# Two pairs of decay tiles, an earlier place for group 1's normalisation, and two weight sums moved, in a gated-linear-attention and ternary-FFN layer

### What is the reference?

```python
q = x @ Wq;  k = x @ Wk * scaling
gk = log_sigmoid(x @ Wkg1 @ Wkg2 + bkg2) / 16
gkc = cumsum(gk, axis=-2)                       # within chunks of 128 tokens
qd = q * exp(gkc);  A = einsum(qd, k * exp(-gkc))
...                                             # chunked linear attention, layernorm of o
o = silu(g) * o
x = x + layernorm(o @ Wo)                       # x here is the layer's input
def act_quant(x):                               # per token, 8 bits, after a Hadamard transform
    scale = 127 / clip(max(abs(x)), EPS);  return clip(round(x * scale), -128, 127) / scale
def weight_quant(w):                            # ternary
    scale = clip(mean(abs(w)), EPS);  return clip(round(w / scale), -1, 1) * scale
...                                             # gate, up, down with both quantised
x = x + layernorm(ffn(layernorm(x)))
```

### What does the change do?

`e1` and `e3` become two tiles each, used in turn by even and odd heads, and the exponentials of head h wait for the key product of head h-2 instead of h-1. The second chunk of group 1 is added and its statistics taken at step -8 instead of -6, and the first two chunks of group 1 are normalised (`xhat`) at step -1 instead of 0. On TensorE the small matmul that sums the gate weights' scale stands at step -26 instead of ahead of step -28, and VectorE reads it at step -25 instead of -28. One of ScalarE's absolute sums moves from behind the output projection's copy of step -13 to ahead of that of step -12, and so behind step -12's Hadamard copies.

```diff
     Transform(1, 4, 4, 5, lambda t: 2.0, lambda t: 1.7, (32, 4, 4, 3, 2, 4),
-              ([-12, -6, -4, 0], [0, 0, 1, 2], [1, 2, 3, 4])),
+              ([-12, -8, -4, 0], [-1, -1, 1, 2], [1, 2, 3, 4])),
...
-    e1 = AT("e1", [128, 1024], BF16, O_Q1 + 6 * KB)
-    e3 = AT("e3", [128, 1024], BF16, O_Q1 + 8 * KB)
+    e1 = [AT(f"e1_{i}", [128, 1024], BF16, O_Q1 + (6, 12)[i] * KB) for i in range(2)]
+    e3 = [AT(f"e3_{i}", [128, 1024], BF16, O_Q1 + (8, 14)[i] * KB) for i in range(2)]
...
-        weight_sums(0)
         for step in range(WO0 + 4, 0):
+            if step == WO0 + 6:
+                weight_sums(0)
             beside(step)
...
-                                in1=e1[:, half * 512:(half + 1) * 512].rearrange(
+                                in1=e1[h % 2][:, half * 512:(half + 1) * 512].rearrange(
...
-                            in1=e3[:].rearrange("p (c f) -> p c f", c=NCH),
+                            in1=e3[h % 2][:].rearrange("p (c f) -> p c f", c=NCH),
...
-            if step == WO0 + 4:
+            if step == WO0 + 7:
                 weight_scales(0)
...
-            if h >= 1:
-                s.wait_ge(s_ked, h)
+            if h >= 2:
+                s.wait_ge(s_ked, h - 1)
             flat = gkc[:].rearrange("p c f -> p (c f)")
-            own(s.activation(out=e1[:], in_=flat, func=AF.Exp, scale=-1.0 / 16.0))
-            own(s.activation(out=e3[:], in_=flat, func=AF.Exp, scale=1.0 / 16.0, bias=-LN16))
+            own(s.activation(out=e1[h % 2][:], in_=flat, func=AF.Exp, scale=-1.0 / 16.0))
+            own(s.activation(out=e3[h % 2][:], in_=flat, func=AF.Exp, scale=1.0 / 16.0, bias=-LN16))
...
             beside_first(step)
+            if step == -12:
+                sum_some(1)
             wo_copy(int(step >= WO1), step - (WO1 if step >= WO1 else WO0))
-            if step < -12 and step % 2:
+            if step < -13 and step % 2:
                 sum_some(1)
             beside_last(step)
```

### What does the profiler show before the change?

The page is one execution under the profiler, slowest core; times in us unless marked ns, Lnnn a source line. Parts: engine busy times, 40 slices in busy tenths (PEclk is TensorE's granted clock), DMA queues, the critical chain, the costliest instruction groups (busy, mean ns, idle before and its releaser), DMA issues.

```text
span 2343.3 us, 30732 instructions; the slowest of 8 cores (2329.9 to 2343.3 us)
## 1 busy us (share of the span) xinstructions
PE 2169.8 (93%) x10489; PEld 1014.9 (43%) x10648; DVE 1199.2 (51%) x1677; ACT 1267.2 (54%) x1340; POOL 76.9 (3%) x140
## 2 busy tenths in 40 slices
PE   4899989999789799999999999999987899999998
PEld 2444435554344343444444444444432344444443
DVE  4564143555655766444444444426677868660025
ACT  4634564434345578777765555556456854750231
POOL 1000000000000010000000000000000000000000
PEclk9999999999999899999999999999998999999999
DMA  8678798978882399998889999865466546822346
GB/s 284 209 233 254 197 239 237 227 190 226 180 212 86 129 298 302 338 336 313 302 301 317 308 316 317 303 227 201 159 233 231 171 133 220 278 77 72 108 162 216
DMA packets 92342, 535.59 MB, mean 229 GB/s; under 512 B 10845, under 2 KB 11101, under 8 KB 37918
## 3 DMA queue, kind: packets, MB, share of 16 engines
q1 hardware_dynamic: 62574, 441.23, 56.1%
q0 software_dynamic: 13488, 63.02, 12.1%
q10 hardware_dynamic: 16128, 29.37, 4.1%
HBM read 529.48 MB, written 37.75 MB: 242 GB/s over the span
## 4 chain that ended last, share of the span: by engine, by line
PE 70%; DVE 12%; issue 8%; ACT 5%; DMA 4%; DVEq 0%; ACTq 0%; SPq 0%; another core or an unknown queue 0%
PE ps L1016 33%; PE ps L1024 13%; PE ps L965 5%; PE ps L797 4%; PE ps L818 4%; PE ps L902 2%; PE ps L763 2%; DVE P L1473 2%; PE ps L738 2%; DVE P L1396 1%; PE ps L688 1%; DMA wfb<-wgt 1%; DMA wfb<-wut 1%; ACT wfb L1806 1%; DVE P L1399 1%
## 5 line engine op out<-in xcount | busy, mean ns | idle before, releaser
L1016 PE MATMUL ps<-xq,tq 128*128 128x512 bf16 x4009 | 894.7, 382 | 20.3 <-DVE P L1563 6.8
L1016 PEld LDWEIGHTS ps<-xq,tq 128*128 128x128 fp8e4 x4096 | 402.0, 98 | 509.2 <-issue 37.5
L1806 ACT ACTIVATE wfb<-wfb,is_col 128x2048 int8<-128x2048 f32 x192 | 381.7, 1995 | 170.3 <-DMA wfb<-wut 88.6
L1607 ACT ACTIVATE wfb<-wfb 128x2048 f32<-128x2048 f32 x173 | 329.2, 1903 | 142.3 <-DMA wfb<-wdt 50.7
L1024 PE MATMUL ps<-tq,P 128*128 128x512 fp8e4 x1664 | 368.1, 382 | 12.9 <-ACT P L1817 7.4
L1364 DVE TENSOR_SCALAR tq<-wfb 128x2048 fp8e4<-128x2048 int8 x176 | 214.5, 1220 | 154.1 <-PE ps L1024 89.7
L1024 PEld LDWEIGHTS ps<-tq,P 128*128 128x128 bf16 x1664 | 163.3, 98 | 213.7 <-issue 21.3
L1563 DVE SCALAR_TENSOR_TENSOR P<-ps,s,P 128x512 f16<-128x512 f32 x128 | 96.0, 750 | 251.8 <-PE ps L1016 251.6
L1556 DVE TENSOR_TENSOR P<-ps,bc_g 128x512 f16<-128x512 f32 x128 | 88.0, 688 | 147.5 <-PE ps L1016 147.5
L1903 ACT ACTIVATE sig_scr<-P 128x512 f16<-128x512 f16 x128 | 78.5, 622 | 156.2 <-DVE P L1556 156.0
L965 PE MATMUL ps<-P,hi_t 128*128 128x512 f16 x640 | 147.3, 381 | 13.9 <-ACT P L1846 7.7
(11 more groups left out here) (200 smaller groups left out, 1911.4 us busy)
## 6 DMA issues: line engine op xcount, KB each, us to landing
wfb<-wgt SPq DMA_DIRECT2D x128, 1024.0 KB, 8.1
wfb<-wut SPq DMA_DIRECT2D x128, 1024.0 KB, 9.6
wfb<-wdt SPq DMA_DIRECT2D x128, 1024.0 KB, 6.7
tq<-tern_d ACTq DMA_DIRECT2D x64, 256.0 KB, 2.8
tern_gu<-tq POOLq DMA_DIRECT2D x48, 256.0 KB, 7.6
tq<-tern_gu ACTq DMA_DIRECT2D x48, 256.0 KB, 4.1
xin<-x_pre SPq DMA_DIRECT2D x8, 1024.0 KB, 7.8
wk_f<-wk SPq DMA_DIRECT2D x8, 1024.0 KB, 15.7
```

The lines of the kernel that those rows point to most:

```text
L1016: mm = t.matmul(out=ps[k % 4][:, 0:512], lhsT=tq[e.slot][:, j, :], rhs=xq[g][:, j, :], start=(j == 0), stop=(j == 15))
L1607: s.activation(out=w, in_=w, func=AF.Abs, accum_out=scol[:, j.col:j.col + 1]).then_inc(s_wab, 1)
L1806: s.activation(out=w.bitcast(I8T)[:, 0:D], in_=w, func=AF.Copy, scale=is_col[:, m:m + 1]).then_inc(s_wsc, 1)
```

### What were the times without the change?

| what | before |
|---|---|
| time, median of 3 runs | 2344.86 us (2343.82 to 2344.88) |
| profiled execution, its own time | 2344.92 us |
| its span, slowest core | 2343.3 us (cores 2329.9 to 2343.3) |
| TensorE busy | 2169.8 us, 93% |
| VectorE busy | 1199.2 us, 51% |
| ScalarE busy | 1267.2 us, 54% |
| query projection, first to last matmul start | 269.9 to 334.1 us |
| TensorE busy in 270 to 334 us; DMA share | 59.87 us; 0.97 |
| TensorE busy in 740 to 793 us; VectorE busy | 43.84 us; 42.63 us |
| DMA share in 342 to 640 us, and in 860 to 900 us | 0.87, and 0.99 |
| VectorE, sum and statistics of group 1's second chunk | 766.31 to 771.38 us |
| VectorE, columns of group 0's maxima after it | begins 771.85 us |

### What did the forecast say?

It took a loop between ScalarE and VectorE, not TensorE, to limit the query projection. Query projection, weight sums, earlier statistics and earlier normalisation summed as 5 + 2 + 3 + 2 = 12 us: 2333 us, range 2326 to 2341.

### Faster or slower?

New time over old: 0.994, so faster.

The changed kernel took 2330.73 us (median of 4 runs, 2328.67 to 2331.76) beside 2344.34 us for the one before (2343.35 to 2344.88): a ratio of 0.994, 95% interval 0.9928 to 0.9952, 13.6 us less. The profiled execution spans 2329.3 us on its slowest core, core 2 (cores 2310.2 to 2329.3).

A forecast was written before the change was run, and what follows sets the result against it.

The forecast's parts named there:

- 5 us from the query projection: Query projection: with two pairs of tiles exponentials wait only for the scan; 6 us counted, 5 reaching the end.
- 2 us from the two moved weight sums: Output projection: weight sum stops waiting for VectorE, up to 1.6 us; Hadamard matmuls for absolute sum, up to 2.4; together 2.
- 3 us from the earlier statistics: Output projection: second chunk's sum at step -8 leaves the place ahead of group 0's columns, partly filling VectorE waits; 3 us.
- 2 us from the earlier normalisation: Group 1: normalising two chunks at step -1 removes most of the transposes' 5.6 us wait at step 1; 2 us counted.
- The two largest terms: 5 us from the query projection's exponential loop and 3 us from the second chunk's earlier sum in the output projection.
- the case named against it: Weight loads set the pace from 272 us on and the earlier sum delays group 0's maxima: 2345 us; within 0.2%: 0.11.
- The first deduction: Query projection: of 9.4 us TensorE waited, about 1 stays for the last product, loads may take some; 6 us counted.
- The second deduction: Attention stage behind the query projection also waits for weight loads, DMA share 0.87, so 5 of 6 us reach the end.

### Why was the prediction right, and which of its terms were wrong?

The forecast of 2333 us (2326 to 2341) held: 2330.73 us, 0.6% faster. It summed 5 us from the query projection, 2 us from the two moved weight sums, 3 us from the earlier statistics and 2 us from the earlier normalisation. The stretches of the profiles give about 7.6, 2.5, 2.5 and 0 us. The two largest terms were right in their mechanism; that the total came so near is in part luck, since 2 us for the normalisation and up to 1.6 us for the scale matmul, which did not exist, were made up by 2 us of clock and by an absolute sum that was worth more than its share.

The main cause of the gain is the loop between ScalarE and VectorE in the query projection. With a second pair of exponential tiles alone the kernel took 2336.54 us beside 2343.29, 6.8 us less where the whole change gave 13.6. One round of the loop in the kernel before:

```profile
327.74 1.06 ACT L1722 ACTIVATE e<-gkc 128x1024 bf16<-128x1024 f32 x1 [2.44 <-DVE kq L1186]
...
330.90 1.08 ACT L1713 ACTIVATE gkln<-ps 128x512 f16<-128x512 f32 x2
...
332.15 2.29 DVE L1168 TENSOR_TENSOR_SCAN gkc<-rmask,gkln 128x1024 f32<-128x1024 f16 x1 [4.51 <-ACT gkln L1713]
...
334.36 1.26 DVE L1180 TENSOR_TENSOR kq<-ps,e 128x512 bf16<-128x512 f32 x2
335.54 0.68 DVE L1186 TENSOR_TENSOR kq<-kq,e 128x1024 bf16<-128x1024 bf16 x1
336.32 1.06 ACT L1722 ACTIVATE e<-gkc 128x1024 bf16<-128x1024 f32 x1 [2.44 <-DVE kq L1186]
```

The timeline of the changed kernel, ScalarE's exponentials of two neighbouring heads and VectorE's pieces between them:

```profile
323.94 1.06 ACT L1723 ACTIVATE e<-gkc 128x1024 bf16<-128x1024 f32 x1 [0.72 <-DVE gkc L1169]
...
327.11 1.08 ACT L1714 ACTIVATE gkln<-ps 128x512 f16<-128x512 f32 x2
...
328.36 2.29 DVE L1169 TENSOR_TENSOR_SCAN gkc<-rmask,gkln 128x1024 f32<-128x1024 f16 x1 [2.79 <-ACT gkln L1714]
...
330.57 1.26 DVE L1181 TENSOR_TENSOR kq<-ps,e 128x512 bf16<-128x512 f32 x2
330.80 1.06 ACT L1723 ACTIVATE e<-gkc 128x1024 bf16<-128x1024 f32 x1 [0.72 <-DVE gkc L1169]
```

The exponentials start behind the scan and beside the product, and the last two come 6.86 us apart (323.94 to 330.80). Before, the chain of waits went exponentials, logs, scan, query product, key product, and round again, and the last four rounds took 8.58 us each (as from 327.74 to 336.32 us). TensorE needs 16 matmuls of 3.45 us in all per half head and one short pair for the gate, 7.3 us per head (2 x 3.45 + 2 x 0.216): before, it was faster than the loop and waited, now it is slower than the loop. The first values matmul followed the first query matmul by 64.0 us instead of 69.6. TensorE's own time in that stretch, without a wait, is 58.2 us (16 x 3.45 + 14 x 0.216), so 5.8 us are left. Of these, waits are 4.4 us in the mean of the cores: 1.9 us for query weights, 1.6 us for gate logs and 0.9 us for the last product.

The step that the forecast left out was the clock. It priced the 5.5 us of idle time ahead of the first values matmul at their length and no more. In the kernel before TensorE stood idle from 334 to 340 us, and then its granted clock was 0.71 for the next five us; in the changed kernel it is 1.00 there. Filling the idle time of the kernel before with 24 matmuls into an unused bank, with the values starting no sooner, took the stretch behind it from 39.3 to 37.3 us and the kernel from 2343.29 to 2340.72 us. So 2.0 us of the gain are clock, and a wait of 5.5 us cost 7.5. The Trainium skill, page "TensorE: Matmul & The Clock Gate", section "What's actually happening", says that TensorE's clock falls to 1.2 GHz when the engine is idle and that activity releases it to 2.4 GHz; by that rule a TensorE kept busy across the wait keeps its full clock, and the traces agree (1.00 with the 24 matmuls, 0.71 without).

Weight loads were the forecast's reason to count 6 us where TensorE waited 9.4 and about 1 was to stay, and to let 5 of the 6 reach the end; that they set the whole pace, at 2345 us, was the case named against it. The first deduction was right. In the projection TensorE's waits fell by 5.6 us in the mean of the cores, and most of what is left hangs on loads: TensorE had hardly waited for query weights before (0.2 us on one core), and the gate logs were late, on the slowest core, behind ScalarE's wait of 8.37 us for a weight tile. The loads that ScalarE waits for feed absolute sums that TensorE does not need there, but they stand ahead of the gate logs that it does need. The second deduction did not come true: from the first values matmul to the first output projection matmul no stretch was longer for the earlier start, with the whole change or with the second pair alone. Whether less traffic would give back the 3.5 us still waited for weights and logs, no run tried.

The term "2 us for both weight sums" was about right in its sum (2.5 us in the stretches) and wrong in its parts. The scale matmul was credited with up to 1.6 us, from a row that has TensorE wait for the reduction that feeds it. That row named the wrong cause. TensorE's timeline of the kernel before:

```profile
652.01 3.40 PE L902 MATMUL ps<-wo_s,P_T 128*128 128x512 bf16 x15 [1.64 <-DVE sred L1341]
655.25 0.28 PE L931 MATMUL ps<-sred,cf_t 128*128 128x1 f32 x2
```

and of the changed one:

```profile
643.66 4.69 PE L902 MATMUL ps<-wo_s,P_T 128*128 128x512 bf16 x21 [1.65 <-DVE P_T L1277]
```

The idle 1.64 us stood ahead of output projection matmuls (L902), and the scale matmul (L931) came 3.2 us later. What those matmuls need is VectorE's last gated product, and with the scale matmul elsewhere the same 1.65 us are there, under the right name. With that matmul put back the kernel took 2328.86 us, no longer than the changed one. ScalarE's absolute sum, in turn, gave more than its wait: without it ahead of the Hadamard copies the group 0 Hadamard matmuls take 24.9 us instead of 27.4 in the mean, and with it put back 28.2. In time that is 1.4 us (2332.11 us with it put back), which the runs do not separate from nothing. A part is again clock. The stretches of the kernel before around its wait, and of the changed one at the same matmuls:

```profile
725.00:729.00 4.00, 1.55 (x7) 0.57 (x6) 0.00 (x0) 3.73 (x7) 0.00 (x0) 0.95 0.22 39
729.00:734.00 5.00, 4.78 (x17) 1.94 (x16) 3.53 (x4) 0.60 (x1) 0.00 (x0) 0.70 0.45 184
```

```profile
719.00:724.00 5.00, 4.22 (x19) 1.97 (x21) 2.35 (x2) 4.04 (x7) 0.00 (x0) 1.00 0.02 5
```

Here the third number from the end is the granted clock: 0.70 for five us behind the wait before, 1.00 in the change. The cores of the kernel before separate the two effects. All eight waited 2.44 us; behind it the clock stayed at 1.00 on four of them, as on core 0, and fell on the other four, as on core 2:

```profile
722.00:727.00 5.00, 5.00 (x25) 2.28 (x24) 4.45 (x5) 1.61 (x4) 0.00 (x0) 1.00 0.38 159
728.00:733.00 5.00, 5.00 (x20) 2.05 (x19) 4.12 (x4) 0.94 (x2) 0.00 (x0) 0.79 0.40 167
```

The first four took 26.5 to 26.6 us for the group 0 Hadamard stretch, the others 28.2 to 28.3, and every core of the changed kernel 24.8 to 24.9. So the shorter wait (0.8 us instead of 2.4) gave 1.6 to 1.7 us, and the clock another 1.7 us where it had fallen.

The term of 3 us for the earlier statistics was right, by the mechanism given: the piece that stood ahead of the maxima's columns, for which the broadcast waited, fills time in which VectorE waits for ScalarE. VectorE in the kernel before:

```profile
758.57 1.23 DVE L1407 TENSOR_TENSOR P<-P 128x2048 f16<-128x2048 f16 x1 [2.61 <-ACT P L1853]
...
766.31 0.80 DVE L1328 TENSOR_SCALAR a_t<-a_t,mvw,rstdw 128x2048 f16<-128x2048 f16 x1
...
768.54 2.47 DVE L1376 BATCH_NORM_STATS2 bst<-x_res 128x6 f32<-128x512 bf16 x4
```

and in the changed one:

```profile
748.87 2.47 DVE L1377 BATCH_NORM_STATS2 bst<-x_res 128x6 f32<-128x512 bf16 x4
...
751.63 2.54 DVE L1408 TENSOR_TENSOR P<-P 128x2048 f16<-128x2048 f16 x2
...
759.48 0.67 DVE L1430 TENSOR_REDUCE amx<-ps 128x4 f32<-128x512 f16 x1
```

The five us of sum and statistics now run where VectorE waited 3.2 us for ScalarE's absolute values: the two maxima (L1408) follow without a gap, where before they had waited 2.61 and 0.57 us. The rest delays the maxima, whose transposes hold TensorE up 4.5 us instead of 1.9, while the broadcast behind them waits 0.2 us instead of 6.9. With the statistics alone put back the time was 2332.86 us, 2.1 us above the changed kernel, which the times alone do not separate; the two stretches around the end of the output projection were 2.5 us longer together. It is not five, because VectorE, not TensorE, sets the end of this stage. The output projection ends 4.7 us sooner, but VectorE's sum of the last chunk, ahead of the first gate banks, begins only 1.3 us sooner on the slowest cores (784.22 us, 50.0 us behind the last group 0 Hadamard matmul, beside 795.49 us, 51.3 us behind it), and TensorE waits 2.2 us more behind the first gate matmul.

The term of 2 us for the earlier normalisation was wrong. It took the 5.6 us wait of the transposes for time that an earlier piece could fill. With the normalisation back at step 0 the kernel took 2330.05 us, no more than with it at step -1. The changed kernel's ScalarE shows where the wait went:

```profile
784.06 2.00 ACT L1807 ACTIVATE wfb<-wfb,is_col 128x2048 int8<-128x2048 f32 x1
790.29 1.28 ACT L1906 ACT_TABLE_LOAD   x1 [4.23 <-DVE P L1557]
791.58 0.63 ACT L1906 ACTIVATE sig_scr<-P 128x512 f16<-128x512 f16 x1
792.23 1.28 ACT L1831 ACT_TABLE_LOAD   x1
793.52 0.20 ACT L1831 ACTIVATE rstd<-mv 128x1 f32<-128x1 f32 x1
...
793.93 1.92 ACT L1839 ACTIVATE P<-ps 128x1024 f16<-128x1024 f16 x2
```

The first transposes run at once, but to copy them out ScalarE must first take the sigmoid of gate bank 0, and that waits for VectorE's evacuation (L1557), which stands behind the last chunk's sum. A load of ScalarE's function table stands ahead of the sigmoid and another behind it, then the last chunk's root (L1831). TensorE waits 8.0 us at the second chunk's transposes instead of 7.9 us at the first's. Whichever piece stands first, the last chunk's sum, statistics and the evacuation behind them set the end. The Trainium skill, page "ScalarE: Activation LUTs", section "What ACT_TABLE_LOAD costs", gives about 1283 ns for a table load and about 2.66 us with the drain; the trace agrees on the load, 1.28 us, but has 1.31 us from the sigmoid's end (791.58 + 0.63) to the next operation (793.52), so no drain shows here, and the measurement decides.

What is not settled: the stretch from the first gate matmul to the output projection was 1.6 us shorter than before in the mean, in the changed kernel and in all six other runs as well (253.0 to 254.1 beside 254.9), also where nothing near it was changed except the idle time ahead. One profile of the kernel before, with 252.1 to 258.8 us between its cores, cannot tell this from its spread. The same holds for the stretch from the first group 1 Hadamard matmul to the first down projection matmul, 1.4 us longer in the changed kernel (989.4 beside 988.0), and 0.7 to 1.7 us longer in all other runs, whatever they changed.

### What carries over to other kernels?

When a chain of waits goes round two engines through one buffer, write the loop out by its durations and see which engine's own time per round lies next below it: a second buffer gains down to that, here from 8.58 us to TensorE's 7.3 us, less what stands next, here 1.9 us of waiting for query weights. Idle time of an engine that runs beside TensorE is followed through its order of work before it is called harmless: a load for a side task held the gate logs up. Idle time of TensorE costs more than its length where the clock falls behind it, so look at the granted clock after the wait as well as at the wait, and on all cores. And before crediting the removal of a wait, look in the timeline at which instruction stands idle and what else it needs; where the engine behind it is the limit, a wait taken away at one place comes back at the next.

### What did the runs show of the hardware that was not expected?

Five and a half us without a matmul cost 2.0 us more in slower matmuls, on all eight cores (38.7 to 40.2 us for a stretch that takes 37.3 us at full clock), and 24 matmuls of no use to the result made the kernel 2.6 us faster (ratio 0.9986, interval 0.9975 to 0.9998).

Behind shorter waits the clock fell on some cores and stayed on others. In the kernel before, the same wait of 2.44 us for a copy was followed by 1.00 on four cores and by 0.77 to 0.79 over the next five us on the other four. A wait of 2.89 us in the query projection was followed by 24 matmuls in five us at 1.00 on core 1, one of 2.82 us by 16 matmuls at 0.66 on core 5. A wait of 0.76 us, in the changed kernel, left it at 1.00. What decides between the two was not measured.
